# More filler products on TensorE at three places of the second half of the attention

## Chip, cores and metric

The kernel runs on 8 cores of one Trainium2 chip, each core on its own half of one of four sequences, with no exchange between cores. The metric is the device time of the slowest core in microseconds. TensorE is called PE here, VectorE DVE, ScalarE ACT, GpSimd POOL and SyncE SP.

## The reference, cut to what matters

A feed-forward block with a router, an attention, and the same feed-forward block again, each with a layer norm ahead and a residual around it:

```python
x = x + 0.5 * _L0_ffn_ref(_layernorm(x), gate_w, gate_up, down, similarity)
x = x + _L0_attn_ref(_layernorm(x), Wq, Wk, Wv, Wo, bo)
x = x + 0.5 * _L0_ffn_ref(_layernorm(x), gate_w, gate_up, down, similarity)
# attention, (4, 256, 256) fp32; 16 query heads of 16, one head of keys and values
q = (x @ Wq).reshape(4, 256, 16, 16); k = x @ Wk; v = x @ Wv
scores = einsum('bihd,bjd->bhij', q, k) / sqrt(16), causal mask, softmax
out = einsum('bhij,bjd->bihd', attn, v).reshape(4, 256, 256) @ Wo + bo
# feed-forward: 32 experts of width 96, all computed, weighted by the router
y = sum_e (silu(x @ wg_e.T) * (x @ wu_e.T)) @ wd_e.T * cw_e
```

## The kernel before, in words

A core owns 128 rows (OWN). For the keys and values of the attention it also needs the other 128 rows of its sequence (OTHER), and computes the first feed-forward block for both. After that only OWN is left. A feed-forward unit is four experts for one tile of rows: GU products (gate and up), activation, TR transposes, DN products into the bank dn.

Each engine walks through a list of steps written out by hand (PE_STEPS line 69, ACT_STEPS line 80, DVE_STEPS line 89, POOL_STEPS line 101), strictly in that order. Semaphores tie the lists together. The steps of the attention are XT (transposes of the normalized tile), QV and KT (queries, values and keys), SC (scores of four heads), PT (transposes of the exponentials), PV (their product with the values), AT and OW (the output). `SC 1 0` is the score step of OTHER for the first four heads; `SC 0 x` and `PT 0 x` are those of OWN. "Second half of the attention" means the steps of OTHER: XT 3, KT 1, QV 1, SC 1 0 to SC 1 3, PT 1 0 to PT 1 3, PV 1 0 to PV 1 3. For each SC step DVE takes the negated maximum (lines 705 and 708), ACT makes the four exponentials (line 491), PE transposes them (PT, line 898), ACT copies the upper part of the result out (p_hi, line 501, recorded at 416), DVE makes the lower part of it (p_lo, line 713), and PE multiplies with the values (PV). For OWN the lower part is made by POOL (line 399), and POOL's `PT 0 3` comes after `CS 0`, which waits for the maxima of SC 1 0 and SC 1 1 (line 402).

`FL n` in PE's list is a place for filler products. At such a place PE issues FILLS[n] products (128x128 stationary, 512 moving columns, bf16) of the identity with itself. For the three places of this change the result goes to the bank dn, which holds nothing that is still wanted by then, and nobody reads it. Their one wait of consequence is for x_added to reach 2 (line 767), which DVE's step XA 1 sets before XT 3 can exist. `FL 6` lies between XT 3 and PV 0 1, KT 1; `FL 7` between SC 1 0 and SC 1 1; `FL 10` between PV 0 3 and PT 1 1. Later places are FL 12 (3 products), FL 13 (5), FL 16 (7) and FL 17 (2).

XT 3 needs the layer norm of OTHER's residual: DVE's statistics, POOL's power (line 363), DVE's xn (line 555). KT 1 needs ACT's copy of XT 3.

Of the kernel before, what the change touches and what calls it, by code (L numbers as in the profile page):

```python
# [121 lines left out]
TANH_UNITS = [0, 1, 16]  # L122


FILLS = {0: 12, 1: 6, 2: 1, 3: 11, 4: 1, 6: 0, 7: 3, 10: 1, 12: 3, 13: 5, 16: 7, 17: 2}
FILLS_OF_ATTENTION, FILLS_AFTER_ATTENTION = 4, 14

LOADS = [(0, 0), (0, 1), (1, 0), (1, 1), (2, 0), (2, 1), (0, 2), (1, 2), (3, 0), (3, 1), (2, 2), (4, 0), (4, 1), (3, 2), (5, 0), (5, 1), (4, 2), (6, 0), (6, 1), (5, 2), (7, 0), (7, 1), (6, 2), (7, 2)]
# [9 lines left out]
def macaron(nc, x_in, weights, gate_t, sim, qvk_w, wo, bo, k_const, out):  # L138
# [4 lines left out]
    with ExitStack() as ctx:  # L143
# [592 lines left out]
        def _(pe):  # L736
            def mm(out_, lhs, rhs, start, stop, **kw):
                return nc.tensor.matmul(out_, lhs, rhs, start=start, stop=stop, **kw)  # L738
# [20 lines left out]
            for step in PE_STEPS:  # L759
                name, n = step[0], step[-1]  # L760
                if name == "FL":
# [4 lines left out]
                    elif n >= FILLS_OF_ATTENTION:  # L766
                        pe.wait_ge(x_added, 2)
                    for _ in range(FILLS[n]):
                        mm(dst[:].rearrange("p (a n) -> p a n", a=HB), ident_b[:], ident_b[:, None, :].to_broadcast([P, HB, P]),
# [201 lines left out]
```

## Time and profile before

| what | us |
|---|---|
| median of 3 runs (lowest to highest) | 156.47 (147.24 to 156.75) |
| the profiled execution, its own time | 147.12 |
| its slowest core, first to last instruction | 145.3 |
| its quickest core | 144.1 |
| busy on the slowest core: PE, DVE, ACT, POOL | 127.5, 92.0, 72.1, 50.2 |

The profiled execution lies 9.35 us below the median of the three runs and 0.12 us below the quickest of them. Its own time is 1.82 us above the span of its slowest core. All windows below are in us from the first instruction of the core named. A row of PE's timeline gives the start of the first product of a group and the length of the group, in which the last product's way through the array is contained, so groups overlap; the spacing of starts is what PE spends. "PEclk" is the granted share of PE's clock: 1.00 is 2.4 GHz and 0.50 is 1.2 GHz.

### The profile page before, as it was taken

What the parts mean: (1) busy time and instruction counts of PE and PEld (TensorE: products, weight loads), DVE (VectorE), ACT (ScalarE), POOL (GpSimd) and SP (SyncE); (2) the same over time, 40 slices, a digit from 0 to 9 for tenths busy, and PEclk for the clock granted to TensorE, in tenths of its full rate; (3) what the DMA queues carried; (4) which work ended last, traced back from release to release, by engine and by line L of the source; (5) the groups of instructions that cost most, each with busy time, mean ns of one, the idle gap of its engine ahead of it and who ended that gap; (6) DMA issues with size and microseconds to landing.
All of it is one profiled execution on the core that took longest, in us unless ns stands there. A gap on an engine that the chain in (4) does not pass through costs nothing.

```text
span 145.3 us, 2467 instructions; the slowest of 8 cores (144.1 to 145.3 us)
## 1 busy us (share of the span) xinstructions
PE 127.5 (88%) x829; PEld 110.3 (76%) x829; DVE 92.0 (63%) x252; ACT 72.1 (50%) x166; POOL 50.2 (35%) x66
## 2 busy tenths in 40 slices
PE   0499997759989999999999985999877999999982
PEld 0239766659889999899998954967543989899982
DVE  0366999996698338957664355147755679848541
ACT  3236795386557525343255986338611554333420
POOL 6124298429995905930020064204400200000020
PEclk9999999999999999999999998555799999999999
DMA  3999999999200000000000000000000000000001
GB/s 67 260 287 291 279 351 308 300 364 332 74 0 7 0 0 0 0 5 0 2 0 0 5 0 0 2 0 5 0 0 0 2 5 0 0 0 0 5 0 36
DMA packets 4812, 10.84 MB, mean 75 GB/s; under 512 B 960, under 2 KB 1472, under 8 KB 4800
## 3 DMA queue, kind: packets, MB, share of 16 engines
q1 hardware_dynamic: 4800, 10.69, 23.5%
q8 instruction: 7, 0.11, 0.3%
q14 instruction: 5, 0.04, 0.1%
HBM read 10.55 MB, written 0.13 MB: 74 GB/s over the span
## 4 chain that ended last, share of the span: by engine, by line
PE 65%; DVE 20%; issue 6%; ACT 4%; DMA 2%; POOL 1%; DVEq 0%; ACTq 0%
PE gu L738 27%; PE dn L738 20%; PE job L738 7%; PE tr L834 6%; DVE w_lo L651 3%; PE job L898 2%; DVE ht_lo L679 2%; DMA x<-x_in 2%; ACT ht_hi L416 2%; PE job L778 1%; DVE h L288 1%; DVE slot L606 1%; DVE prod L612 1%; DVE cand L618 1%; PE tr L738 1%
## 5 line engine op out<-in xcount | busy, mean ns | idle before, releaser
L738 PE MATMUL gu<-w_hi,xt_hi 128*128 128x384 f32 x96 | 34.5, 360 | 4.0 <-DVE h L670 1.5
L376 POOL TENSOR_TENSOR w_lo<-raw,w_hi 128x768 fp32r<-128x768 f32 x15 | 30.1, 2031 | 13.0 <-ACT w_hi L416 13.0
L738 PE MATMUL gu<-w_lo,xt_hi 128*128 128x384 f32 x96 | 32.3, 337 | 0.0
L738 PE MATMUL gu<-w_hi,xt_lo 128*128 128x384 f32 x96 | 24.8, 339 | 0.0
L416 ACT ACTIVATE ht_hi<-tr 128x384 fp32r<-128x384 f32 x24 | 11.8, 491 | 22.6 <-PE tr L834 22.6
L738 PEld LDWEIGHTS gu<-w_hi,xt_hi 128*128 128x128 f32 x96 | 18.1, 188 | 5.2 <-issue 4.9
L679 DVE TENSOR_TENSOR ht_lo<-tr,ht_hi 128x384 fp32r<-128x384 f32 x24 | 13.3, 555 | 12.9 <-ACT ht_hi L416 12.8
L416 ACT ACTIVATE w_hi<-raw 128x768 fp32r<-128x768 f32 x24 | 19.7, 839 | 1.4 <-DMA raw<-weights 1.4
L738 PE MATMUL dn<-w_hi,ht_hi 128*128 128x256 f32 x72 | 19.2, 296 | 0.0
L738 PEld LDWEIGHTS gu<-w_lo,xt_hi 128*128 128x128 f32 x96 | 18.1, 189 | 0.0
L738 PE MATMUL dn<-w_lo,ht_hi 128*128 128x256 f32 x72 | 18.0, 280 | 0.0
L738 PEld LDWEIGHTS gu<-w_hi,xt_lo 128*128 128x128 f32 x96 | 17.4, 188 | 0.0
L462 ACT ACTIVATE h<-gu 128x192 f32<-128x192 f32 x28 | 9.2, 329 | 12.4 <-PE gu L738 12.4
L738 PE MATMUL dn<-ident_b 128*128 128x512 bf16 x43 | 14.2, 471 | 0.0
L738 PEld LDWEIGHTS dn<-w_hi,ht_hi 128*128 128x128 f32 x72 | 13.6, 188 | 0.1
L738 PEld LDWEIGHTS dn<-w_lo,ht_hi 128*128 128x128 f32 x72 | 13.6, 189 | 0.0
L834 PE MATMUL tr<-ident,h 128*128 128x128 f32 x72 | 12.0, 276 | 1.0 <-DVE ht_lo L679 0.8
L738 PE MATMUL dn<-w_hi,ht_lo 128*128 128x256 f32 x72 | 12.5, 282 | 0.4 <-DVE ht_lo L679 0.4
L288 POOL TENSOR_TENSOR h<-h,cw 128x384 f32<-128x384 f32 x3 | 2.4, 827 | 29.8 <-DVE h L673 25.0
L288 DVE TENSOR_TENSOR h<-h,cw 128x384 f32<-128x384 f32 x13 | 10.6, 822 | 0.2
L738 PEld LDWEIGHTS dn<-w_hi,ht_lo 128*128 128x128 f32 x72 | 10.2, 188 | 0.6 <-DVE ht_lo L679 0.6
L651 DVE TENSOR_TENSOR w_lo<-raw,w_hi 128x768 fp32r<-128x768 f32 x9 | 10.5, 1178 | 0.0
(156 smaller groups left out, 201.8 us busy)
## 6 DMA issues: line engine op xcount, KB each, us to landing
raw<-weights SPq DMA_DIRECT2D x24, 384.0 KB, 11.0
raw_qvk<-qvk_w SPq DMA_DIRECT2D x1, 400.0 KB, 11.5
x<-x_in SPq DMA_DIRECT2D x2, 128.0 KB, 4.5
wo_sb<-wo SPq DMA_DIRECT2D x1, 256.0 KB, 13.4
bo_sb<-bo SPq DMA_DIRECT2D x1, 128.0 KB, 14.4
out_x<-x SPq DMA_DIRECT2D x1, 128.0 KB, 1.7
sim_bd<-sim SPq DMA_DIRECT2D x4, 4.0 KB, 5.1
gate_raw<-gate_t SPq DMA_DIRECT2D x1, 32.0 KB, 6.0
```

The lines of the kernel that those rows point to most:

```text
L288: V.tensor_tensor(mine, mine, cw[:, t, g * EG:(g + 1) * EG, None].to_broadcast([P, EG, F]), ALU.mult).then_inc(weighed, 1)
L376: V.tensor_tensor(w_lo[:, c, :], raw[:, c, :], w_hi[:, c, :].bitcast(f32), ALU.subtract)\
L416: return nc.scalar.activation(out_, in_, ACT.Copy, scale=scale)
L462: nc.scalar.activation(mine, gates, ACT.Silu, scale=rstd[:, t:t + 1] if late else 1.0).then_inc(gate_done, 1)
L606: note(V.tensor_tensor(w8, expd[:, 0:nt, E:E + TOP], total[:, 0:nt, None].to_broadcast([P, nt, TOP]), ALU.mult))
L612: V.tensor_tensor(prod4, rows[:, :, None, :].to_broadcast([P, SEC, PRIM, E]), onehot[:, i, None, 0:PRIM, :].to_broadcast([P, SEC, PRIM, E] ...
L618: note(V.tensor_reduce(cand[:, i], prod[:].rearrange("p (j k e) -> p j k e", j=SEC, k=PRIM), AX, ALU.add))
L651: V.tensor_tensor(w_lo[:, c, :], raw[:, c, :], w_hi[:, c, :].bitcast(f32), ALU.subtract)\
L679: V.tensor_tensor(ht_lo[:, n % 2, :], tr_bank[:, 0:FC * P], ht_hi[:, n % 2, :].bitcast(f32), ALU.subtract).then_inc(ht_ready, 1)
L738: return nc.tensor.matmul(out_, lhs, rhs, start=start, stop=stop, **kw)
L834: ins = nc.tensor.transpose(tr_bank[:, j * P:(j + 1) * P], h[:, n % HR, j * P:(j + 1) * P], ident[:])
L898: ins = nc.tensor.transpose(dst[:, a * P:(a + 1) * P], probs[:, c % 2, a, :], ident[:])
```

## The change

One table is changed, and nothing else: the number of filler products at FL 6, FL 7 and FL 10.

```diff
-FILLS = {0: 12, 1: 6, 2: 1, 3: 11, 4: 1, 6: 0, 7: 3, 10: 1, 12: 3, 13: 5, 16: 7, 17: 2}
+FILLS = {0: 12, 1: 6, 2: 1, 3: 11, 4: 1, 6: 14, 7: 6, 10: 4, 12: 3, 13: 5, 16: 7, 17: 2}
```

## Rows read from the trace of the kernel before

**Rows 1.** The page, part 2: TensorE's granted clock in 40 slices.
```profile
PEclk9999999999999999999999998555799999999999
```

**Rows 2.** The page, part 4: shares of the chain that ended last.
```profile
PE 65%; DVE 20%; issue 6%; ACT 4%; DMA 2%; POOL 1%; DVEq 0%; ACTq 0%
```

**Rows 3.** The view of cores: span and mean granted clock of the slowest.
```profile
core 2: 145.3 us, clock 0.953
```

**Rows 4.** Windows, core 2: length, PE, PEld, DVE, ACT, POOL busy (instructions), PEclk, DMA.
```profile
86.40:89.40 3.00, 1.16 (x16) 0.76 (x12) 1.95 (x7) 2.68 (x9) 1.03 (x3) 1.00 0.00 0
...
89.65:89.90 0.25, 0.00 (x0) 0.03 (x1) 0.06 (x1) 0.15 (x1) 0.25 (x1) 0.52 0.00 0
...
89.90:101.60 11.70, 11.50 (x69) 9.01 (x70) 5.81 (x18) 5.68 (x17) 2.77 (x8) 0.50 0.01 2
99.90:103.30 3.40, 3.22 (x29) 2.41 (x27) 2.44 (x8) 3.06 (x12) 0.42 (x3) 0.50 0.02 5
...
103.25:103.50 0.25, 0.25 (x3) 0.25 (x3) 0.00 (x0) 0.25 (x2) 0.25 (x2) 0.87 0.00 0
...
103.40:106.80 3.40, 2.36 (x27) 1.24 (x26) 3.10 (x13) 1.06 (x4) 1.45 (x4) 1.00 0.00 0
```

**Rows 5.** Windows, core 1: where its clock falls and rises.
```profile
87.25:87.50 0.25, 0.00 (x0) 0.00 (x0) 0.14 (x1) 0.25 (x1) 0.00 (x0) 0.79 0.00 0
...
101.00:101.25 0.25, 0.25 (x2) 0.00 (x0) 0.25 (x1) 0.25 (x2) 0.00 (x0) 0.91 0.00 0
```

**Rows 6.** PE's timeline, core 2: start, length, what [idle before].
```profile
6.10 5.26 PE L738 MATMUL dn<-ident_b 128*128 128x512 bf16 x12
...
88.97 0.41 PE L778 MATMUL job<-ident,xn 128*128 128x128 f32 x2 [1.22 <-DVE xn L555]
...
89.90 0.45 PE L738 MATMUL job<-xt_hi,wqvk_hi 128*128 128x128 f32 x1 [0.25 <-issue]
...
92.45 1.11 PE L898 MATMUL job<-ident,probs 128*128 128x128 f32 x4
93.50 1.11 PE L738 MATMUL gu<-ks,qs 49*128 49x128 f32 x4
94.55 1.46 PE L738 MATMUL dn<-ident_b 128*128 128x512 bf16 x3
...
109.05 1.67 PE L738 MATMUL tr<-ident_b 128*128 128x512 bf16 x7
```

**Rows 7.** PE's timeline, core 1: the first fillers and XT 3.
```profile
5.47 4.45 PE L738 MATMUL dn<-ident_b 128*128 128x512 bf16 x12
...
87.53 0.66 PE L778 MATMUL job<-ident,xn 128*128 128x128 f32 x2 [1.22 <-DVE xn L555]
```

**Rows 8.** PE's timeline, core 2, full clock: KT 0's first and last, a score step.
```profile
72.61 0.30 PE L738 MATMUL job<-xt_hi,wqvk_hi 128*128 128x128 f32 x1
...
73.09 0.39 PE L738 MATMUL job<-xt_lo,wqvk_hi 128*128 128x128 f32 x2
...
85.54 0.66 PE L738 MATMUL job<-ks,qs 49*128 49x128 f32 x4
```

**Rows 9.** ACT's timeline, core 2: KT 1, SC 1 0, SC 1 1, PT 1 3.
```profile
91.45 0.37 ACT L484 ACTIVATE k_hi<-job,k_const_sb 128x128 fp32r<-128x128 f32 x1 [1.65 <-PE job L738]
...
95.58 1.14 ACT L491 ACTIVATE probs<-gu,neg_max 128x128 f32<-128x128 f32 x4 [0.88 <-DVE neg_max L708]
98.01 1.14 ACT L491 ACTIVATE probs<-gu,neg_max 128x128 f32<-128x128 f32 x4 [1.30 <-DVE neg_max L708]
...
103.84 0.60 ACT L416 ACTIVATE p_hi<-job 128x512 f16<-128x512 f32 x1 [0.25 <-PE job L898]
```

**Rows 10.** ACT's waits in 86:106, core 2: us in total, times, longest.
```profile
ACT p_hi L416 <- PE job L898: 0.7, 3, 0.3
```

**Rows 11.** DVE's timeline, core 2: the maximum of SC 1 0.
```profile
94.65 0.69 DVE L705 TENSOR_REDUCE neg_max<-gu 128x4 f32<-128x512 f32 x1 [1.84 <-PE gu L738]
```

**Rows 12.** POOL's timeline, core 2: the lower part for PV 0 3.
```profile
98.22 1.15 POOL L399 TENSOR_TENSOR p_lo<-p_all,p_hi 128x512 f16<-128x512 f32 x1
```

## The prediction

> **What bounds the kernel now.** I read the chain of waits first: PE holds 65% of it and DVE 20% [rows 2], so PE's pace decides unless a stretch shows otherwise. Then the clock line of the page: full speed except from about the 28th to the 32nd of 40 slices, the second half of the attention [rows 1]. The view of cores gives the slowest, core 2 [rows 3]. Its windows show what happens: from 86.4 to 89.4 us PE is busy for only 1.16 of 3.00 us, because XT 3 waits for the layer norm; at 89.66 (worked out from the mean of 0.52 in its window) the clock falls from 2.4 to 1.2 GHz, and at about 103.3 it returns [rows 4]. In between, from 89.9 to 101.6, PE has 11.50 of 11.70 us busy at half clock, with DVE and ACT under 6 us each [rows 4]. So PE at half speed is the bound there, and twice the clock would move the bound to the chain of ACT and DVE.
>
> **Where the fall lies against the new products.** The big addition, 14 fillers at FL 6, starts when XT 3 is through PE. On core 2 that is about 89.29, since its two transposes start at 88.97 and take 0.41 us with a tail of some 0.1 [rows 6], so 0.37 us ahead of the fall. On core 1 the clock had fallen by 87.40 (mean 0.79 in that window), ahead of the start of XT 3 at 87.53 [rows 5, 7]. The fillers stand behind the idle time that went before the fall and not in it. On core 1 they can't prevent it; on core 2 they would have 0.37 us to do so. I therefore take it that the clock still falls, and that the fillers bring it back earlier.
>
> **Prices of a filler.** At half clock three take 1.46 us with a tail of 0.60 contained, so (1.46 - 0.60)/2 = 0.43 each; at full clock seven take 1.67 with a tail of about 0.39, so 0.213 each [rows 6]. I use 0.43 and 0.216 (512 columns with a small overhead).
>
> **FL 6, 14 more.** How long they stay at half clock is bounded by the twelve fillers at the start. On core 1 they took 4.45 us: 4.45 - 0.39 - 11 x 0.216 = 1.68, over 0.214 gives 7.9 at half clock, 3.4 us until the clock was up [rows 7]. On core 2 they took 5.26 us: 11.6 at half clock, 5.0 us [rows 6]. Fourteen fillers so cost 3.4 + 6.1 x 0.216 = 4.7 us, or 5.0 + 2.4 x 0.216 = 5.5 us; if the clock doesn't fall, 14 x 0.216 = 3.0 us; if it doesn't return, 6.0 us. I take 4.7, because PE had work just before them here, which it had not at the start. KT 1 then starts at 89.29 + 4.7 + 0.25 (PV 0 1) = 94.25 instead of 89.90 [rows 6]. That hides only the 0.25 us that PE idled before KT 1. **Delay: 4.35 us.** KT 1, QV 1, PT 0 3 and SC 1 0 are queued behind it, and ACT and DVE wait for them; no other queue is touched, as the fillers write a bank nobody reads and wait for what was long done.
>
> **What the full clock gives back, counted from the start of KT 1.** KT 1 and QV 1 took 92.45 - 89.90 = 2.55 us, PT 0 3 1.05 [rows 6]. Halved they take 1.28 and 0.53; KT 0 bears it out, with 0.7 us from its first product to past its last [rows 8]. ACT's k_hi takes 0.37 [rows 9] and DVE's ks behind it about as long, and both end under PE's QV 1 and PT 0 3. SC 1 0 starts at 1.8 and ends at 1.8 + 0.66 = 2.5 [rows 8]. Before, its maximum started at 94.65, which is 4.75 [rows 11].
>
> FL 7, three more: SC 1 0 occupies PE until 2.33, six fillers (1.3 us) until 3.6, SC 1 1 ends at 4.3, and DVE's maximum and minimum take 95.58 - 94.65 = 0.93 [rows 9, 11]. The exponentials of SC 1 1 start at 5.25 against 98.01 - 89.90 = 8.11 before [rows 9]. ACT is busy with those of SC 1 0 from about 3.5 to 4.6, so FL 7 costs 0.6 us of what could be won; that is contained.
>
> From there on ACT works nearly without pause: 103.84 - 98.01 = 5.83 us to the last copy of PT 1 3, of which 0.7 was waiting for PE's transposes [rows 9, 10]. At full clock these waits go. FL 10, three more: POOL's lower part for PV 0 3 starts after the maximum of SC 1 1 and takes 1.15 [rows 12], to about 6.55; PV 0 3 and four fillers (0.86) bring PE to 7.7 and PT 1 1 to 8.2, where ACT would be free at 8.0. I add 0.3 for it. The last copy starts at 5.25 + 5.83 - 0.7 + 0.3 = 10.65 instead of 103.84 - 89.90 = 13.94. **Gain: 3.3 us.** What comes behind it (p_lo, PV 1 3, AT, OW, XT 4) already ran at full clock before [rows 4], and stays as long as it was. If FL 7 and FL 10 had cost nothing the gain would be 4.1; if the clock came back at the later time it is still 3.3, as that time is in the delay.
>
> **Sum:** +4.35 - 3.3 = +1.05 us. The profiled execution has 147.12, of which 145.3 are the span [rows 3]; so 148.2 us. All of this is for executions like the profiled one. The median of the three runs shown is 9.35 us above it, for a reason that the profile does not show, and my forecast is +0.7% on either.
>
> **Rivals.**
>
> 1. *The clock does not fall.* The 0.37 us of fillers ahead of the fall on core 2, or another position of the fall, suffice. Against it: core 1 falls ahead of XT 3 [rows 5, 7], and the slowest of eight counts. KT 1 at 89.29 + 3.0 + 0.25 = 92.55 is a delay of 2.65, minus 3.3 is -0.65: 146.5 us. With the gain of 4.1, -1.45: 145.7. Chance 0.18.
>
> 2. *Slower: the clock returns, and falls a second time.* Place: the PT 1 steps at full clock, when ACT and DVE are the bound and PE waits between transposes. The point that decides: whether PE, at full clock, does enough between SC 1 1 and FL 12. The price: FL 12, FL 13 and FL 16 with 3, 5 and 7 products then run at 0.43 instead of 0.216, which is 15 x 0.214 = 3.2 us on the path; +4.25 gives 151.4. For it: two thirds of PE's work there are transposes, and the pauses grow as PE gets faster. Against it: before, from 103.4 to 106.8, PE was busy for 2.36 of 3.40 us at full clock, pauses and all, and kept it [rows 4]; and now there are seven fillers more than the four in the stretch. Moreover the clock rose at 103.3 on core 2 after 3.40 us with 3.22 busy in which PT 1 transposes had the largest part and only one filler stood [rows 4]. The Trainium skill says in "TensorE: Matmul & The Clock Gate", Part 4: PE-mode transpose, that transposes don't count as activity for the clock gate in the way products do. By that rule this rival would be the likeliest and the time 151.4 and not 148.2 us; the rise at 103.3 speaks against the rule. Chance 0.17.
>
> 3. *Slower: the fillers don't bring the clock back*, and it returns only as late in the work as before. Then FL 6 delays KT 1 to 89.29 + 6.0 + 0.25 = 95.54, by 5.65, the six at FL 7 and FL 10 add 6 x 0.43 = 2.6, and nothing is won: +8.2, 155.3 us. For it: PE was busy for nearly all of 11.7 us without getting the clock back [rows 4]. Against it: those were narrow products and short keys, while the dense fillers at the start did bring it back on both cores [rows 6, 7]. Chance 0.07.
>
> **How the numbers follow.** The forecast, fall and early return, has 0.52, with its own range of 147.4 to 149.0: the upper end is the filler price of 5.5 (+1.85), the lower a gain of 4.1 at a delay of 4.35 (+0.25). The three rivals have 0.42. The remaining 0.06 goes to a gain over 2% by something that I didn't size, such as a shorter chain of ACT than its rows add up to. A measurement of this kernel can tell about 2% from no change, which is 2.9 us: 144.2 and 150.1 are the bounds. Faster: 0.06. Slower: rivals 2 and 3, 0.24. Within: 0.52 + 0.18 = 0.70. The range takes in the forecast, rival 1 at its price and rival 2 up to its price: 146.0 to 151.4. Left out are rival 3, the unsized gain, and the outer ends.
>
> **What would show it.** In the profile of the changed kernel the first clock fall should be at 87 to 90 us as before, with 14 fillers behind XT 3 in 4.7 us on the slowest core; the clock should be at 1.00 again by 91 to 94.5 us, and KT 1 start near 94. The exponentials of SC 1 1 should start 5.3 us after it and the last p_hi copy 10.7 us after it, with ACT's waits for PT gone. FL 16 should still take 1.67 us; 3.0 would be rival 2. No value of 0.50 at all behind XT 3, and fillers in 3.0 us, would be rival 1. What would make the prediction wrong most easily is a clock that falls at another time than in this one execution, since the whole balance is 4.35 us paid against 3.3 us won.

## The result, and the profile after

| what | before | after |
|---|---|---|
| median of 4 runs, us (lowest to highest) | 151.86 (146.65 to 156.75) | 154.37 (148.5 to 162.5) |
| the profiled execution, its own time | 147.12 | 148.5 |
| its slowest core, first to last instruction | 145.3 | 146.6 |
| mean granted clock | 0.953 | 0.988 |

The ratio is 1.0116, 95% interval 1.0076 to 1.0155: the change makes the kernel slower by 1.2%, and the interval does not reach 1. Each median mixes two executions near 147 or 148.6 with two near 156.6 or 161, in which (shown for the kernel after) two cores of one die had a lower granted clock (0.82 or 0.84 against 0.988), and the ratio leaves those out and takes in two more of the kernel after (148.63 and 148.84). Two later measurements gave 1.0114 (1.0090 to 1.0139) and 1.0097 (1.0074 to 1.0120).

The page of the changed kernel, its clock in 40 slices, against [rows 1]:

```profile
PEclk9999999999999999999999996899999999999999
```

The low stretch is two slices long and not five. The windows of its slowest core, core 0 (length, busy time of PE, PEld, DVE, ACT and POOL with instructions, PEclk, DMA), against [rows 4]:

```profile
86.20:89.20 3.00, 1.16 (x13) 0.80 (x9) 1.97 (x7) 2.70 (x9) 1.03 (x3) 1.00 0.00 0
89.00:89.25 0.25, 0.25 (x3) 0.13 (x2) 0.00 (x0) 0.01 (x1) 0.25 (x1) 1.00 0.00 0
89.25:89.50 0.25, 0.25 (x2) 0.10 (x1) 0.00 (x0) 0.25 (x1) 0.25 (x1) 0.87 0.00 0
89.50:92.80 3.30, 3.30 (x9) 1.18 (x8) 0.42 (x1) 0.13 (x1) 0.63 (x1) 0.50 0.00 0
92.75:93.00 0.25, 0.25 (x2) 0.10 (x1) 0.00 (x0) 0.00 (x0) 0.00 (x0) 0.81 0.00 0
94.00:105.00 11.00, 9.05 (x95) 6.72 (x91) 6.77 (x21) 7.56 (x24) 2.91 (x10) 1.00 0.01 2
```

PE is busy for 1.16 of 3.00 us in the stretch ahead, as before; the clock falls at about 89.4, stays at 1.2 GHz under fillers alone (3.30 of 3.30 us busy), and is back at about 92.8. Behind it the attention runs at 2.4 GHz, with PE busy for 9.05 of 11.00 us. The chain that ended last still goes through PE up to 102.8 us, FL 7's six products and FL 10's four included; from 103.1 to 107.5 it goes through ACT and DVE (exponentials, p_hi, p_lo). PE's timeline of the same core, against [rows 6]:

```profile
88.80 0.41 PE L778 MATMUL job<-ident,xn 128*128 128x128 f32 x2 [1.22 <-DVE xn L555]
89.04 4.87 PE L738 MATMUL dn<-ident_b 128*128 128x512 bf16 x14
93.75 0.19 PE L738 MATMUL job<-v,p_hi 128*128 128x49 bf16 x1
...
93.96 0.31 PE L738 MATMUL job<-xt_hi,wqvk_hi 128*128 128x128 f32 x1
...
96.47 1.47 PE L738 MATMUL dn<-ident_b 128*128 128x512 bf16 x6
...
101.15 1.02 PE L738 MATMUL dn<-ident_b 128*128 128x512 bf16 x4
...
110.40 1.67 PE L738 MATMUL tr<-ident_b 128*128 128x512 bf16 x7
```

From XT 3 to KT 1 there are 93.96 - 88.80 = 5.16 us, where there were 0.93. The fillers are the difference: 4.71 us from their start to that of PV 0 1. The clock is 1.00 throughout 94 to 105 us, so it does not fall a second time on this core. FL 16 takes the same 1.67 us as before, which would not show that by itself: in the first experiment below it also takes 1.67 us on core 3, where the clock did fall a second time and was back before FL 16. ACT's timeline, core 0, against [rows 9]: KT 1's copy, the exponentials of SC 1 0 and SC 1 1, the copies of PT 1 1 and PT 1 3:

```profile
94.86 0.37 ACT L484 ACTIVATE k_hi<-job,k_const_sb 128x128 fp32r<-128x128 f32 x1 [5.23 <-PE job L738]
...
97.50 1.14 ACT L491 ACTIVATE probs<-gu,neg_max 128x128 f32<-128x128 f32 x4 [0.42 <-DVE neg_max L708]
99.49 1.14 ACT L491 ACTIVATE probs<-gu,neg_max 128x128 f32<-128x128 f32 x4 [0.85 <-DVE neg_max L708]
...
102.65 0.60 ACT L416 ACTIVATE p_hi<-job 128x512 f16<-128x512 f32 x1 [0.50 <-PE job L898]
...
105.08 0.60 ACT L416 ACTIVATE p_hi<-job 128x512 f16<-128x512 f32 x1
```

From the start of KT 1 to the last copy there are 105.08 - 93.96 = 11.12 us, where there were 13.94. Paid 4.23, won 2.82: +1.4 us, against +1.3 in the spans and +1.4 in the executions' own times. These are the slowest core of before, core 2, and that of after, core 0. The balance is the same on the others: from the start of XT 3 to the end of the span a core took 56.2 to 56.6 us before and 57.6 to 58.0 after.

### The profile page after: what moved, and what is told of

It reads as the page before. It is cut to its first block, busy times and chain, and to the rows that moved or that the text cites. A ratio compares the mean times of both kernels' runs of the same rounds, so it can differ in the third digit from the quotient of the medians.

```text
span 146.6 us, 2507 instructions; the slowest of 8 cores (145.1 to 146.6 us)
## 1 busy us (share of the span) xinstructions
PE 127.6 (87%) x849; PEld 108.5 (74%) x849; DVE 92.2 (63%) x252; ACT 71.8 (49%) x166; POOL 50.1 (34%) x66
## 4 chain that ended last, share of the span: by engine, by line
PE 65%; DVE 20%; issue 7%; ACT 4%; DMA 2%; POOL 1%; DVEq 0%; ACTq 0%
PE gu L738 26%; PE dn L738 23%; PE tr L834 6%; PE job L738 5%; DVE w_lo L651 3%; DVE ht_lo L679 2%; DMA x<-x_in 2%; ACT ht_hi L416 2%; PE job L898 2%; PE job L778 1%; DVE h L288 1%; DVE slot L606 1%; DVE prod L612 1%; DVE cand L618 1%; DVE stats L540 1%
## 5 line engine op out<-in xcount | busy, mean ns | idle before, releaser
L738 PE MATMUL dn<-ident_b 128*128 128x512 bf16 x63 | 19.4, 459 | 0.0
L738 PEld LDWEIGHTS dn<-ident_b 128*128 128x128 bf16 x63 | 6.8, 114 | 8.6 <-issue 5.3
```

## The experiments

All differ from the kernel before in filler products and their places only; ratios are to the kernel before on the same chip, with their 95% intervals.

**FL 6 alone.**

```diff
-6: 0, 7: 3, 10: 1,
+6: 14, 7: 3, 10: 1,
```

> Only FL 6 is changed (14), FL 7 and FL 10 stay at 3 and 1. Theory: the 14 fillers cost 4.2 us of delay at KT 1, the full clock behind them gives 2.8 us back when FL 7 and FL 10 are 6 and 4, and three fillers less at FL 7 start the exponentials of SC 1 1 about 0.6 us sooner: 0.5 to 0.9 us under the changed kernel, so a ratio to the kernel before of 1.004 to 1.008. Rival (the six added at FL 7 and FL 10 are needed to keep the clock): the clock falls a second time between SC 1 1 and FL 12, mean granted clock under 0.98, ratio 1.02 or more.

Measured: 1.0046 (1.0026 to 1.0067), median 147.79 us, as the theory had it; the six products at FL 7 and FL 10 account for 0.7% of the 1.2%. ACT's timeline of core 0, KT 1's copy, the exponentials of SC 1 1 and the last copy:

```profile
94.94 0.37 ACT L484 ACTIVATE k_hi<-job,k_const_sb 128x128 fp32r<-128x128 f32 x1 [5.23 <-PE job L738]
...
98.93 1.14 ACT L491 ACTIVATE probs<-gu,neg_max 128x128 f32<-128x128 f32 x4 [0.20 <-DVE neg_max L708]
...
103.94 0.60 ACT L416 ACTIVATE p_hi<-job 128x512 f16<-128x512 f32 x1
```

The exponentials start 3.99 us after k_hi, where the changed kernel has 4.63 (99.49 - 94.86), and the last copy 9.0 us after it, where that has 10.2. But the rival is not all wrong. This is core 3, the slowest, in its windows:

```profile
94.30:101.00 6.70, 5.70 (x57) 4.41 (x55) 3.99 (x13) 4.03 (x12) 2.15 (x6) 1.00 0.00 1
101.10:104.40 3.30, 3.09 (x29) 2.46 (x30) 2.48 (x8) 2.71 (x11) 0.20 (x1) 0.50 0.02 5
```

Its clock had fallen at 87.4, 0.9 us ahead of its XT 3, and came back only at 94.2, after 6.8 us and not 3.4; it fell a second time at about 101, in PE's wait ahead of PV 0 3. Its span is 146.8 us; that of the seven others is 143.8 to 145.6. Three of the six executions have such a core (clock 0.965) and took 148.0 to 148.7 us, the three others 147.3 to 147.6. One core of the profiled execution, core 5, did not fall in the attention at all.

**FL 7 and FL 10 alone.**

```diff
-6: 0, 7: 3, 10: 1,
+6: 0, 7: 6, 10: 4,
```

> Only FL 7 and FL 10 are changed (6 and 4), FL 6 stays at 0. Theory: the clock falls as before, and until it is back each of the six added fillers costs 0.43 us on a stretch bound by PE: +2.6 us, ratio 1.015 to 1.018, unless the clock comes back sooner than before, which would take off 1 to 2 us. Rival (the fillers at these places were the useful part of the change): the clock is back by 97 us and the ratio is under 1.00.

Measured: 1.0180 (1.0157 to 1.0203), the theory's upper end. On the slowest core (core 4) the clock was at 0.50 for 16.9 us, and the six and four fillers ran there at half speed:

```profile
88.20:105.10 16.90, 16.04 (x91) 11.55 (x92) 6.87 (x22) 7.65 (x24) 3.51 (x8) 0.50 0.01 1
```

```profile
94.29 2.74 PE L738 MATMUL dn<-ident_b 128*128 128x512 bf16 x6
...
100.81 1.89 PE L738 MATMUL dn<-ident_b 128*128 128x512 bf16 x4
```

That is (2.74 - 0.60)/5 = 0.43 us each. The cores differ: the clock was back after about 10.2 us on three of them (on core 3 at 96.7, as the rival had it), after 13.7 us as before on three, and after 17.1 us on two. The three with the early return end at 145.1 to 146.2 us, the five others at 146.2 to 147.5, so even an early return did not pay for the fillers. Of the change's two parts this one is the more harmful alone; it costs less beside FL 6, as its fillers then run at 2.4 GHz.

**Fillers in the gap ahead of the fall.**

```diff
-    PV 0 0, PT 0 2, XT 3, FL 6,
+    PV 0 0, FL 8, PT 0 2, FL 5, XT 3, FL 6,
-6: 0, 7: 3, 10: 1,
+5: 5, 6: 0, 7: 3, 8: 2, 10: 1,
```

> FL 6, 7 and 10 as in the kernel before (0, 3, 1), and seven new fillers where PE idled ahead of the fall: two ahead of PT 0 2 (idle 0.62 us) and five ahead of XT 3 (idle 1.22 us), 1.5 us of fillers at full clock in 1.8 us of idle time. Theory: the fall comes from this idle time, so it does not come any more; the fillers delay nothing, the whole attention runs at 2.4 GHz, and the gain is the 3.3 us worked out for the full clock plus 0.6 for the shorter FL 7: 3.3 to 3.9 us, ratio 0.973 to 0.978, mean granted clock 1.00. Rival (transposes do not count for the clock gate, as one page of the Trainium skill has it): the stretch stays too empty and the clock falls here or one stretch later, mean clock 0.95 to 0.98, ratio 0.99 to 1.00.

Measured: 0.9820 (0.9804 to 0.9837), 144.35 us. This is better than the rival's time and short of the theory's. The clock fell on some cores and not on others:

```profile
core 0: 142.4 us, clock 0.976
core 1: 139.9 us, clock 1.000
core 2: 140.2 us, clock 1.000
```

Three cores never fell and end at 139.8 to 140.2 us. Five fell, four of them around KT 1, QV 1 and the first scores, some 3 us later than before, and end at 141.7 to 142.4. On core 0 PE was busy for 2.44 of the 3.00 us in which it had 1.16, and the fall came at 92.0 instead:

```profile
86.20:89.20 3.00, 2.44 (x20) 1.37 (x19) 1.53 (x7) 2.64 (x8) 1.22 (x2) 1.00 0.00 0
89.30:91.90 2.60, 2.60 (x21) 2.36 (x22) 1.11 (x6) 0.96 (x3) 1.01 (x4) 1.00 0.01 3
92.00:98.75 6.75, 6.54 (x49) 4.74 (x48) 4.49 (x13) 4.66 (x15) 1.65 (x4) 0.50 0.01 2
```

With the idle time ahead of XT 3 filled, no core falls there; so that stretch of little work is what brought the fall, and further weak places lie behind it. In the stretch before core 0's fall PE was busy for all of 2.60 us, PEld (weight loads) for 2.36 of them; it holds KT 1, QV 1 with its products of 16 columns, PT 0 3 and SC 1 0. The rival had allowed for a fall "one stretch later", so this run does not decide whether transposes count. The fifth core (core 7) fell at 96.1, around PV 0 3.

**Six at FL 6.**

```diff
-6: 0,
+6: 6,
```

> FL 6 has 6 products and not 14; FL 7 and FL 10 as before (3 and 1). Theory: in the changed kernel the clock was back 3.4 us after it fell on every core, while eight of the 14 ran at half clock and six behind it at full clock; those six are only a delay. With six in all the delay is about 2.3 us, and if the clock still returns at that moment the gain is 2.8 to 3.2 us: ratio 0.994 to 0.999. Rival (it takes a long run of fillers to bring the clock back, as in the 3.4 to 5.0 us at the start): six don't do it, the clock stays at half into the scores, and the ratio is 1.01 to 1.02.

Measured: 1.0090 (1.0059 to 1.0121), neither the theory's value nor the rival's. This ratio rests on three of five executions. In the two left out, 148.95 and 149.13 us, two and three cores had a mean clock of 0.942 to 0.954, as the slowest core below; with them the median is 148.66 us, 1.0116 times the 146.96 of the kernel before beside it, which lies in the rival's range. In the profiled execution seven of eight cores end at 143.1 to 143.5 us, quicker than any core in the profiled executions of the kernels before and after (144.1 and 145.1 at the least). The eighth ends at 146.2 and sets the time:

```profile
core 3: 146.2 us, clock 0.942
core 4: 143.2 us, clock 0.976
core 5: 143.1 us, clock 0.988
```

Its clock stayed at half for 16.9 us:

```profile
86.70:103.60 16.90, 15.81 (x89) 11.31 (x90) 7.19 (x21) 8.00 (x24) 3.54 (x9) 0.50 0.01 1
```

After six fillers the clock is back on seven cores, 3.4 us after its fall, and not on the one that fell earliest (86.6 us, ahead of XT 3 by 0.8). Three of the seven fell again near 98. Eight fillers more cost at least 8 x 0.216 = 1.7 us on every core. What they buy is seen on one core of each kind: where the clock was not back after 3.4 us, with 14 it was after 6.8 (core 3 of the first experiment), with six after 17.

**The changed kernel with the gap filled**, the case of the prediction's first rival.

```diff
-    PV 0 0, PT 0 2, XT 3, FL 6,
+    PV 0 0, FL 8, PT 0 2, FL 5, XT 3, FL 6,
-6: 0, 7: 3, 10: 1,
+5: 5, 6: 14, 7: 6, 8: 2, 10: 4,
```

> The changed kernel (14, 6 and 4) with the same seven fillers ahead of PT 0 2 and XT 3. This is the case of the prediction's first rival: no fall, and the 14 fillers all at full clock. Theory: 14 x 0.216 = 3.0 us instead of the 4.9 us that they took, so 1.9 us under the changed kernel, 0.4 to 0.7 us under the kernel before: ratio 0.994 to 0.999, mean clock 1.00. Rival (the fall at XT 3 has another cause than the idle time): the clock falls as before, the 14 take 4.9 us again, ratio 1.01 to 1.02.

Measured: 1.0061 (1.0041 to 1.0081), between the ranges of theory and rival. The theory's mechanism held and its time did not. No core falls at XT 3, and the 14 take the time of the full clock; PE's timeline, core 2:

```profile
89.01 3.18 PE L738 MATMUL dn<-ident_b 128*128 128x512 bf16 x14
```

(3.18 - 0.39)/13 = 0.215 us each, and 1.69 us less than in the changed kernel. Yet this core is one of the two slowest, at 146.3 us, as its clock fell at 99.1, in PE's wait ahead of PV 0 3:

```profile
88.80:99.00 10.20, 9.23 (x74) 6.12 (x74) 4.23 (x13) 4.29 (x14) 3.19 (x7) 1.00 0.01 2
99.15:102.50 3.35, 3.28 (x25) 2.23 (x26) 1.69 (x5) 1.47 (x6) 0.21 (x1) 0.50 0.00 0
```

From the start of KT 1 to the last copy of PT 1 3 this core took 12.5 us, and a core without a fall 11.1: the second fall costs 1.4 us. In the three other executions three, five and seven cores show 0.988, as this one. The six cores that did not fall in the attention end at 143.5 to 145.3 us; those of the kernel before ended at 144.1 to 145.3. So even with no fall the 14, 6 and 4 use up nearly all that the full clock gives.

**Fillers only where PE waits.**

```diff
-    PV 0 0, PT 0 2, XT 3, FL 6,
+    PV 0 0, FL 8, PT 0 2, FL 5, XT 3, FL 6,
-    PV 0 2, PT 1 0, PV 0 3, FL 10,
+    PV 0 2, PT 1 0, FL 10, PV 0 3,
-    PT 1 3, PV 1 2, FL 12,
+    PT 1 3, FL 11, PV 1 2, FL 12,
-6: 0, 7: 3, 10: 1,
+5: 5, 6: 2, 7: 3, 8: 2, 10: 4, 11: 2,
```

> FL 7 at 3; seven fillers ahead of PT 0 2 (2) and XT 3 (5); two at FL 6, where PE idled 0.32 us; the place of FL 10 moved ahead of PV 0 3, where PE waits 1 us for POOL's lower part, with four; two new ones ahead of PV 1 2, where PE waits for DVE. Theory (the clock falls where PE has too little to do at full clock, transposes count, and fillers put into waits are free): no core falls, mean clock 1.00 on all eight, and the slowest core is as quick as those cores of the kernel with the filled gap that never fell (139.8 to 140.2 us), at most 0.5 us more for FL 6 and FL 10: ratio 0.962 to 0.970. Rival (the falls that were left there come from chance, not from the load): some cores still fall to 0.976 to 0.988 and the ratio stays at 0.98.

Measured: 0.9729 (0.9709 to 0.9750), median 143.03 us (142.9 to 143.46): 2.7% quicker than the kernel before and 3.8% quicker than the changed one (0.9729/1.0116). No core falls in the attention; the slowest core's view and its windows:

```profile
core 7: 141.2 us, clock 0.999
```

```profile
86.30:89.20 2.90, 2.57 (x17) 1.24 (x14) 1.90 (x7) 2.64 (x9) 0.94 (x3) 1.00 0.00 0
89.90:101.00 11.10, 9.97 (x100) 6.97 (x100) 8.34 (x26) 8.08 (x25) 4.41 (x13) 1.00 0.01 2
```

The theory's clock came true, and its time was 0.3% too low: the slowest core ends at 141.2, where it had at most 140.7. The fillers are not the reason. On all eight cores KT 1 starts 0.93 us after XT 3, the last copy of PT 1 3 9.9 us after KT 1, and the span ends 52.3 to 52.4 us after XT 3, the same three values as on the cores of the filled gap that never fell. But those three cores had XT 3 at 87.5 to 87.9 us, and the slowest here has it at 88.8. The theory took the quickest cores for what the slowest would do.

**The changed kernel twice more**, for its ratio and for how often its executions land near 160 us.

> The changed kernel unchanged, for how it stands to the kernel before on the chip of the other experiments, and how often executions land at the upper level at which the first medians lay. Theory (that level has nothing to do with the fillers): most executions at 148 to 149 us, ratio 1.009 to 1.014, and the upper level as rare as for the kernel before on this chip (at most 1 in 10). Rival (fillers draw the die into the lower clock): half the executions at 160 us, while the kernel before stays at 147.

Measured: 1.0114 (1.0090 to 1.0139); 148.62, 148.74, 148.77, 158.96 and 161.69 us, and the kernel before beside it 146.66 to 147.34 in nine executions.

> The changed kernel once more, to count how often its executions land near 160 us: so far four of nine did, and three of twenty-four of the kernel before, at 156 to 158. Theory (chance of the chip at the time): about as seldom as the kernel before beside it. Rival (the added fillers bring it on): again about half of them, with the kernel before at 147. In both cases the undisturbed executions stand at 1.009 to 1.014.

Measured: 1.0097 (1.0074 to 1.0120); six executions of 147.99 to 148.91 us, and the kernel before 146.87 to 147.45 in ten. In all, four of 17 executions of the changed kernel stood near 160 us (with the two more of the first measurement), three of 34 of the kernel before near 157, and none of the 29 of the six other kernels. Whether the fillers have a part in it stays open: the third measurement speaks against it, the second for it.

## Why the prediction was right or wrong

**The stated time was wrong.** 148.2 us with a range of 146.0 to 151.4 was forecast, and the median is 154.37. The step that failed is the one behind the sum: "All of this is for executions like the profiled one." Two of the three times of before (147.24, 156.47, 156.75) lay far above the profiled execution. The prediction named the distance of the median, 9.35 us, and put it at nothing in the time and in the range, without a reason. Measured for the kernel after, that distance is 5.87 us (154.37 against 148.5), and it alone carries the median out of the range: the profiled execution took 148.5 us, 0.3 over the forecast. Why some executions are so long stays open. The prediction also took +0.7% "on either" level. Near 147 us it is 1.2%; of the long executions there are too few for a statement (160.14 and 162.5 against 156.47 and 156.75).

**The direction and the size of the change** were near: +1.05 us or 0.7% forecast, 1.2% (0.8 to 1.6) measured, 1.4 us in the profiled executions. The steps:

- *The clock still falls, and the fillers bring it back.* Held on all eight cores of the profiled execution (0.988 each), with the return 3.4 us after the fall on each; in its other executions near 148 us four cores show 0.998, so nearly no time at half clock. The fall came at 89.4 on core 0, inside the fillers and 0.4 us after their start. These 0.4 us of fillers did not prevent it; seven fillers ahead of XT 3 did, on all eight cores.
- *FL 6 costs 4.35 us.* 4.23 measured (5.16 - 0.93). The 14 took 4.71 us (93.75 - 89.04), as forecast from the start of the kernel [rows 7], 3.4 us of them at half clock.
- *The full clock gives 3.3 us back.* This term was mis-sized: 2.82. The exponentials of SC 1 1 started 5.53 us after KT 1 and not 5.25, as each step of PE was 0.05 to 0.1 us longer than forecast (SC 1 0 starts at 1.92 and not 1.8, six fillers take 1.40 and not 1.3). From there the last copy took 5.59 and not 5.43, mostly because ACT waited 0.50 us for PT 1 1 and not 0.3.
- *FL 7 costs 0.6, and both 0.8, of what could be won.* The prediction's own terms, 0.6 and 0.3, add up to 0.9. Measured are 0.64 and 1.2 us on core 0 beside the experiment without them, 0.7% in the times. So FL 10 costs nearly 0.6 us and not 0.3, along the chain foreseen: POOL's lower part, PV 0 3, four fillers, PT 1 1.
- *Rival 1, no fall:* its time, 146.5, came out too low. In the experiment with the gap filled KT 1 is delayed by 2.54 us (forecast 2.65) and the gain is again 2.8 and not 3.3, so a core without a fall wins 0.3 us and not 0.65; and two cores fell later.
- *Rival 2, a second fall:* it did not come in the three profiled executions of the changed kernel, 24 cores. In its ten other executions near 148 us, four cores show a mean clock of 0.977, which is twice the time at half clock; whether by a second fall or by a late return is not shown. With other fillers it does occur, near the wait ahead of PV 0 3: on core 3 of the first experiment, on some cores with six, and with the gap filled even beside the 6 and 4 at FL 7 and FL 10. So those products do not rule it out, and why the changed kernel keeps the clock there stays open. The forecast priced the fall through FL 12, FL 13 and FL 16, at 3.2 us; where it came, it took the PT 1 steps instead, lasted 3.4 us and cost 1.4. FL 16, named as its sign, does not show it.
- *The rule that transposes don't count.* The Trainium skill says in "TensorE: Matmul & The Clock Gate", Part 4: PE-mode transpose, that a transpose doesn't count as PE-busy the same way. By that rule the stretch of PT 1 steps was the likeliest to lose the clock. It kept it on all 24 profiled cores of the changed kernel, on core 0 with 9.05 of 11.00 us busy. That does not prove that a transpose counts as much as a product, as fillers stand among them.

## What to carry to other kernels

Filler products that are to hold up the clock belong into the idle time that comes before its fall. In this kernel they delayed nothing there: seven brought 1.8%, and twenty behind it cost 1.2%. Look in the trace for the stretch of thin work before the clock falls and for PE's waits in it, and check every core, since the falls differ by core and the slowest sets the time. And when the median shown lies far from the profiled execution, the range of a forecast has to hold that distance.

## What had not been expected of the hardware

The same program on eight cores has its clock fall at different places of the work: from 87.0 to 89.4 us in the changed kernel. On the two profiled cores with 14 or 6 at FL 6 where it fell 0.8 us or more ahead of XT 3 (core 3 of the first experiment and core 3 with six), it was not back after 3.4 us; in the profiled executions of the changed kernel it fell at most 0.7 us ahead of XT 3, and was back after 3.4 us on all 24 cores. With six at FL 6 this made one core 2.7 us or more slower than the other seven. A busy PE does not keep the clock either: it fell after 2.60 us with PE busy for all of it, a part of that in products of 16 columns, and stayed at half for 16.9 us with PE busy for 16.04 or 15.81.
